# Routing 8,192 (token, expert) pairs in six units, each with its own rows sent at once

### What is the reference?

```python
def _L0_ffn_ref(x, Wr, br, W1, b1, W2, b2):
    ...
    logits = xf @ Wr + br
    topk_logits, topk_idx = jax.lax.top_k(logits, TOP_K)
    gates = jax.nn.softmax(topk_logits, axis=1)
    combine = jnp.zeros((T, E), xf.dtype).at[jnp.arange(T)[:, None], topk_idx].add(gates)
    ...
    for e in range(E):
        h = jax.nn.relu(xf @ W1[e] + b1[e])
        y = h @ W2[e] + b2[e]
        out = out + combine[:, e:e + 1] * y
...
h = h + _L0_ffn_ref(_layernorm(h, axis=-1), ...)
```

### Which lines change?

Routing is dealt in six units: chunks 0, 1, 2 and 3 alone, then 4 and 5, then 6 and 7. After each unit PE computes that unit's ranks and counts, DVE updates a running count, opens new pages where an expert's page is full (so an expert's pages need not be neighbours), computes the unit's slots, and POOL sends the unit's rows. ACT makes the normalised x straight into `S.xn`, in place of two DVE operations and a POOL copy for each chunk. The router's bias is a 65th row of its weights against a row of ones in `xT`, in place of a DVE addition; maximum and index are taken from PSUM.

```diff
-             (S.wr0[:, :], A["wr0"]), (S.br0[:, :], A["br0"].partition_broadcast(128)),
+             (S.wr0[0:D, :], A["wr0"]), (S.wr0[D:D + 1, :], A["br0"].rearrange("(o e) -> o e", o=1)),
 ...
+    UNITS = [(0, 1), (1, 1), (2, 1), (3, 1), (4, 2), (6, 2)]
+    NU = len(UNITS)
+    HALF = 63.5
 ...
-            def normed(c, r, reused):
-                x_st.start(dve, c)
-                if reused:
-
-                    dve.wait_ge(turned, c - 1)
-                    dve.wait_ge(kept, c - 1)
-                normalise(nc, S, x_st, xr[:, r, :, :], bass.ds(c * CH, CH))
-                x_st.mark("x")
-                x_st.end()
-
-            def chunk(c, r, before, after):
-
-                if before and after:
-                    normed(c + 1, 1 - r, True)
+            def choose(c, r):
                 st.start(dve, c)
-                tiles = bass.ds(c * CH, CH)
+                tiles = slice(c * CH, c * CH + CH)
                 dve.wait_ge(scored, c + 1)
-                st.do(V.tensor_tensor(logits[:, :, :], S.ps[2 + r][:, 0:CH * E0].rearrange("p (k e) -> p k e", e=E0),
-                                      bc(S.br0[:, :].unsqueeze(1), [128, CH, E0]), ALU.add))
-                st.mark("logits")
-                for k in range(CH):
-                    st.done(V.max(top[:, k, :], logits[:, k, :]))
+                for k in range(CH):
+                    st.done(V.max(top[:, k, :], S.ps[2 + r][:, E0 * k:E0 * k + E0]))
                 st.wait()
                 for k in range(CH):
-                    st.done(V.max_index(top_i[:, k, :], top[:, k, :], logits[:, k, :]))
+                    st.done(V.max_index(top_i[:, k, :], top[:, k, :], S.ps[2 + r][:, E0 * k:E0 * k + E0]))
+                st.mark("chosen")
                 st.done(V.tensor_tensor(S.gates[:, 1, tiles], top[:, :, 1], top[:, :, 0], ALU.subtract))
                 st.wait()
                 st.do(V.tensor_copy(top_f[:, :, :], top_i[:, :, 0:2]))
@@ -1227,57 +1221,77 @@
                                             bc(top_f[:, :, j:j + 1], [128, CH, E0]), ALU.is_equal))
                 st.wait()
                 st.do(V.tensor_tensor(both[:, tiles, :], hot[:, 0, tiles, :], hot[:, 1, tiles, :], ALU.add))
+                st.mark("marked")
 ...
+            def slots(u, first, chunks):
+                n = CH * chunks
+                q = slice(CH * first, CH * first + n)
+                now, then = held[:, u % 2, :], held[:, (u + 1) % 2, :]
+                wide = lambda a: bc(a.unsqueeze(1), [128, n, E0])
+                rk, jp, sm = rank[:, 0:n, :], jump[:, 0:n, :], slot_m[:, 0:n, :]
+                done, do, wait = sl.done, sl.do, sl.wait
+                done(V.tensor_tensor(over[:, :], count[:, :], now, ALU.subtract))
+                done(V.scalar_tensor_tensor(base[:, :], now, -HALF, page[:, :], ALU.add, ALU.add))
+                dve.wait_ge(ranked, u + 1)
+                wait()
+                done(V.tensor_tensor(count[:, :], count[:, :], S.ps[6 + u % 2][:, 0:E0], ALU.add))
+                wait()
+                done(V.tensor_tensor(rk, S.ps[4 + u % 2][:, 0:n * E0].rearrange("p (b e) -> p b e", e=E0), wide(over[:, :]), ALU.add))
+                sl.mark(("ranks taken", u))
+                done(V.tensor_scalar(turns[:, :], count[:, :], 1.0 / 128, ROUND, ALU.mult, ALU.add))
+                wait()
+                done(V.tensor_tensor(sm, rk, wide(base[:, :]), ALU.add))
+                do(V.tensor_scalar(then, turns[:, :], -ROUND, 128.0, ALU.add, ALU.mult))
+                do(V.tensor_tensor(added[:, :], then, now, ALU.subtract))
+                do(V.tensor_tensor_scan(ends[:, u, :], bc(one[:, :], [128, E0]), added[:, :],
+                                        0.0 if u == 0 else ends[:, u - 1, E0 - 1:E0], ALU.mult, ALU.add))
+                do(V.tensor_tensor(step[:, :], ends[:, u, :], then, ALU.subtract))
+                do(V.tensor_tensor(step[:, :], step[:, :], page[:, :], ALU.subtract))
+                done(V.scalar_tensor_tensor(jp, rk, HALF, wide(step[:, :]), ALU.is_ge, ALU.mult))
+                done(V.scalar_tensor_tensor(move[:, :], added[:, :], 0.0, step[:, :], ALU.is_gt, ALU.mult))
+                wait()
+                done(V.tensor_tensor(sm, sm, jp, ALU.add))
+                done(V.tensor_tensor(page[:, :], page[:, :], move[:, :], ALU.add))
+                wait()
+                for j in range(2):
+                    done(V.tensor_tensor(picked[:, j, 0:n, :], hot[:, j, q, :], sm, ALU.mult))
+                wait()
+                for j in range(2):
+                    done(V.reduce_sum(slot_f[:, j, q], picked[:, j, 0:n, :], AX.X))
+                wait()
+                do(V.tensor_copy(S.slot_u[:, :, q], slot_f[:, :, q]))
+                sl.mark(("slots", u))
 ...
+            sl.done(V.memset(count[:, :], HALF))
+            sl.done(V.memset(held[:, 0, :], 0.0))
+            sl.done(V.memset(page[:, :], 0.0))
+            sl.mark("set")
 ...
+            V.scalar_tensor_tensor(nmr[:, :], S.stat[:, :, 0], -1.0, S.rstd[:, :], ALU.mult, ALU.mult).then_inc(scaled, 1)
+            for u, (first, chunks) in enumerate(UNITS):
+                for c in range(first, first + chunks):
+                    choose(c, c % 2)
+                slots(u, first, chunks)
             sl.mark("routed")
 
+            do(V.tensor_tensor(first_slot[:, :], S.iota_part[:, :], first_slot[:, :], ALU.mult))
+            do(V.tensor_scalar(past[:, :, :], ends[:, :, :], first_slot[:, 0:1], None, ALU.is_le))
+            do(V.reduce_sum(passed[:, :], past[:, :, :], AX.X))
+            do(V.scalar_tensor_tensor(passed[:, :], passed[:, :], float(E0), passed[:, :], ALU.is_lt, ALU.mult))
+            do(V.reduce_sum(owner[:, :], passed[:, :], AX.X))
+            sl.mark("owner")
 ...
-            dve.wait_ge(counted, 1)
-            do(V.tensor_tensor_scan(before[:, :, :].rearrange("p e b -> p (e b)"), carry[:, :, :].rearrange("p e b -> p (e b)"),
-                                    S.bank[:, 4:8, :].rearrange("p n f -> p (n f)"), 0.0, ALU.mult, ALU.add))
-
-            do(V.tensor_scalar(n_tiles[:, :], before[:, :, B - 1], 1.0 / 128, 63.5 / 128, ALU.mult, ALU.add))
-            do(V.tensor_scalar(n_tiles[:, :], n_tiles[:, :], ROUND, None, ALU.add))
-            do(V.tensor_scalar(n_tiles[:, :], n_tiles[:, :], -ROUND, 128.0, ALU.add, ALU.mult))
-            do(V.tensor_tensor_scan(ends[:, :], bc(carry[:, 0, 1:2], [128, E0]),
-                                    n_tiles[:, :], 0.0, ALU.mult, ALU.add))
-            do(V.tensor_tensor(base[:, :], ends[:, :], n_tiles[:, :], ALU.subtract))
-            dve.wait_ge(counted, 2)
-
-
-            for n in range(NQ):
-                q = slice(QB * n, QB * n + QB)
-                do(V.tensor_tensor(before[:, :, q], before[:, :, q], bc(base[:, :].unsqueeze(2), [128, E0, QB]), ALU.add))
-                do(V.tensor_tensor(slot_m[:, q, :], S.ps[n][:, :].rearrange("p (b e) -> p b e", e=E0),
-                                   before[:, :, q].rearrange("p e b -> p b e"), ALU.add))
-                for c in range(2):
-                    sl.done(V.tensor_tensor(picked[:, c, q, :], hot[:, c, q, :], slot_m[:, q, :], ALU.mult))
-                sl.wait()
-                for c in range(2):
-                    sl.done(V.reduce_sum(slot_f[:, c, q], picked[:, c, q, :], AX.X))
-                sl.wait()
-                do(V.tensor_copy(S.slot_u[:, :, q], slot_f[:, :, q]))
-                sl.mark(("slots", n))
 ...
-            def keep(c, r, before, after):
-                x_st.after(pool, "x", c)
-                nc.gpsimd.tensor_copy(S.xn[:, bass.ds(c * CH, CH), :], xr[:, r, :, :]).then_inc(kept, 1)
-            all_chunks(pool, keep)
-            pool.wait_ge(kept, NCH)
-            for b in range(B):
-                if b % QB == 0:
-                    sl.after(pool, ("slots", b // QB))
-                for c in range(2):
-                    nc.gpsimd.indirect_dma_start(A["slot_x"], bass.IndirectOffsetOnAxis(ap=S.slot_u[:, c, b:b + 1], axis=0),
-                                                 S.xn[:, b, :], None).then_inc(scattered[c], 16)
-            for c in range(2):
-                pool.wait_ge(scattered[c], 16 * B)
+            for u, (first, chunks) in enumerate(UNITS):
+                sl.after(pool, ("slots", u))
+                for b in range(first * CH, (first + chunks) * CH):
+                    for j in range(2):
+                        nc.gpsimd.indirect_dma_start(A["slot_x"], bass.IndirectOffsetOnAxis(ap=S.slot_u[:, j, b:b + 1], axis=0),
+                                                     S.xn[:, b, :], None).then_inc(scattered[j], 16)
+            for j in range(2):
 ...
+            def turn_x(c, r):
+                pe.wait_ge(normed, c + 1)
+                if c >= 2:
+                    pe.wait_ge(xT_copied, c - 1)
+                for k in range(CH):
+                    last = nc.tensor.transpose(S.ps[r][0:D, T * k:T * k + T], S.xn[:, c * CH + k, :], S.ident[:, :])
```

(145 more changed lines are left out.)

### What did one profiled run look like?

The page is one execution under the profiler, slowest core; times in us unless marked ns, Lnnn a source line. Parts: engine busy times, 40 slices in busy tenths (PEclk is TensorE's granted clock), DMA queues, the critical chain, the costliest instruction groups (busy, mean ns, idle before and its releaser), DMA issues. The chain is left out here.

```text
span 793.1 us, 12067 instructions
## 1 busy us (share of the span) xinstructions
PE 499.1 (63%) x4134; PEld 362.1 (46%) x4135; DVE 489.7 (62%) x1515; ACT 230.4 (29%) x394; POOL 245.9 (31%) x335
## 2 busy tenths in 40 slices
PE   0698599100089374073008999846677666999997
PEld 0366477100067251062007998323444343677676
DVE  5687533599949797931025555135888873567666
ACT  0221132760033111010002343023345444544441
POOL 1121221485500000677724442466654100000000
PEclk9999999655579555555558999876688998999999
DMA  4143000000000620000013554101110000000000
GB/s 166 34 119 139 1 1 1 0 0 0 0 1 2 129 87 0 19 26 26 25 27 79 121 113 95 22 19 23 21 20 17 2 2 1 1 14 7 7 14 14
DMA packets 58122, 27.69 MB, mean 35 GB/s; under 512 B 48298, under 2 KB 55178, under 8 KB 57293
## 3 DMA queue, kind: packets, MB, share of 16 engines
q1 hardware_dynamic: 37070, 18.53, 8.8%
q10 hardware_dynamic: 16896, 4.20, 2.4%
q0 software_dynamic: 4096, 4.20, 2.1%
HBM read 15.37 MB, written 11.54 MB: 34 GB/s over the span
## 5 line engine op out<-in xcount | busy, mean ns | idle before, releaser
L1314 POOL DMA_INDIRECT slot_x<-xn,slot_u x64 | 63.9, 998 | 41.1 <-DVE before L1264 21.9
L1732 POOL DMA_INDIRECT yg<-slot_y,slot_u x64 | 61.7, 964 | 29.9 <-issue 18.2
L2126 PE MATMUL banks<-w,hid 128*128 128x64 f32 x512 | 63.9, 278 | 0.0
L2126 PEld LDWEIGHTS banks<-w,hid 128*128 128x128 f32 x512 | 59.6, 191 | 7.2 <-issue 7.2
L2014 DVE TENSOR_TENSOR parts<-banks,share 128x512 f32<-128x512 f32 x32 | 34.3, 1073 | 35.1 <-PE banks L2126 35.1
L1035 PE MATMUL banks<-ident,qk_rows 128*128 128x128 f32 x32 | 6.1, 323 | 74.5 <-PEq L764 74.5
L2186 ACT ACTIVATE hid<-banks,b 128x512 f32<-128x512 f32 x64 | 40.4, 684 | 35.9 <-PE banks L2117 35.9
L1555 POOL COPY w1e<-w 65x128 f32 x128 | 32.9, 305 | 52.6 <-PE banks L1450 39.2
L1441 PE MATMUL banks<-ident,xs 128*64 128x128 f32 x128 | 17.9, 285 | 48.3 <-DVE xsT L1541 48.3
L1477 ACT ACTIVATE xsT<-banks 64x512 f32<-64x512 f32 x32 | 17.4, 585 | 86.6 <-PE banks L1441 86.6
L1523 DVE COPY w2e<-w 128x64 f32 x128 | 20.4, 219 | 33.4 <-PE banks L1461 29.8
(11 more groups left out here) (370 smaller groups left out, 1247.9 us busy)
## 6 DMA issues: line engine op xcount, KB each, us to landing
slot_x<-zeros SPq DMA_DIRECT2D x4, 1024.0 KB, 7.0
xs<-slot_x SPq DMA_DIRECT2D x32, 128.0 KB, 2.4
slot_y<-ys ACTq DMA_DIRECT2D x32, 128.0 KB, 1.9
x_bc<-in_x SPq DMA_DIRECT2D x1, 2048.0 KB
w<-in_w SPq DMA_DIRECT2D x1, 2048.0 KB
idx_bc<-idx_scratch SPq DMA_DIRECT2D x1, 1024.0 KB, 4.7
slot_x<-xn,slot_u POOLq DMA_INDIRECT x64, 2.1
yg<-slot_y,slot_u POOLq DMA_INDIRECT x64
```

The source lines that it names most:

```text
L1314: nc.gpsimd.indirect_dma_start(A["slot_x"], bass.IndirectOffsetOnAxis(ap=S.slot_u[:, c, b:b + 1], axis=0), S.xn[:, b, :], None).then_inc(s ...
L1732: nc.gpsimd.indirect_dma_start(yg[:, j, b, :], None, A["slot_y"], bass.IndirectOffsetOnAxis(ap=S.slot_u[:, j, b:b + 1], axis=0)).then_inc( ...
L2126: last = M(y_bank(k)[:, D * e:D * e + D], hid[:, r, e, T * k:T * k + T], S.w2_1[:, e, :], start=False, stop=(e == E1 - 1))
```

### How long did it take before?

| | |
|---|---|
| median of 3 runs | 794.41 us (794.31 to 794.79) |
| the profiled execution | 794.87 us, span 793.1 us |
| PE, PEld, DVE busy | 499.1 us (63%), 362.1 us (46%), 489.7 us (62%) |
| ACT, POOL busy | 230.4 us (29%), 245.9 us (31%) |
| L1314 POOL, 64 indirect DMAs to `slot_x` | 63.9 us busy, 998 ns each |
| L1214, the first chunk's logits on DVE | start at 272.31 us |
| L1344 PE, counts, 4 products of 512 columns, bf16 | 3.6 us |
| L1348 PE, ranks, 3 products of 512 columns, bf16 | 1.5 us |
| L1364 PE, `comb` loop, 64 products | 14.7 us |
| L1314, idle of POOL ahead of them, in this stage | 41.1 us |

### Did it help?

Run time went down by 3.5%.

The changed kernel takes 767.33 us (median of 4 runs, 763.41 to 768.26), the kernel before 794.36 us beside it (median of 4, 792.92 to 794.79). The ratio is 0.9653 with a 95% interval of 0.9617 to 0.9690: 27 us less. The profiled execution took 768.26 us, and its span is 766.5 us against 793.1 us.

A forecast was written before the change was run, and what follows sets the result against it. POOL's 64 sends were taken to bound the routing stage; sent early, last slots at 352, plus 3, 31 and 1 to 2 us, end it at about 387.5 instead of 410.5, 23 us less: 771.5 us, range 765 to 781.

The forecast's parts named there:

- The cause, sending while routing: Routing stage: POOL's 64 indirect DMAs, one per 1.30 us, set the end; the change starts them after the first chunk.
- A new tail, the bias loop: Routing stage's end: DVE's second-bias loop starts after the last slots and ends the stage at about 387.5, not 410.5: 23 us less.
- the last unit's 16 sends: POOL after the last slots at 352: 16 sends left, 21 us plus 7 to the stage's end, at 380.
- the pacemaker: Routing stage: DVE would set the pace, with units of 10.8 and 18 us, close to POOL's 10.4 and 20.8.
- DVE's time per unit: Routing on DVE: choice, wait for PE's counts and slots take 10.8 us for one chunk, 18 for two; last slots at 352.
- The stages behind: Stages after routing: they do the same work on as many pages.
- The way to slower: Routing stage: sends and DVE's small operations delay each other, units take 1.4 times as long, kernel 803 us; chance of slower 0.04.

### Why was the prediction right, and where a term was off?

The prediction was 771.5 us, in a range of 765 to 781; measured were 767.33 against 794.36 us, a ratio of 0.9653 (0.9617 to 0.9690). The kernel is faster because POOL's 64 sends now run beside the routing: with the sends alone held back to the end of routing it takes 819.76 us.

**The cause, sending while routing: right.** The claim was that 64 sends of 1.3 us each set the end of the stage, and that starting them after the first chunk lets them run beside the routing. They now start at 282.6 us in place of 320.5, and the stage lasts 114.8 us in place of 145.9. Holding the sends back to the end of routing, with all else kept, made the stage 168.5 us long and the kernel 819.76 us, 2.8% slower than before. So early sends are worth 53.6 us of the stage; the heavier routing costs the rest of it back: the last slots come 80 us into the stage, where the first came 55 us into it before. The lighter preparation alone (x normalised on ACT, the bias as a row, maximum and index from PSUM) gave 787.25 us and a stage 7.2 us shorter; routing in six units with the old preparation gave 769.05 us and a stage 24.7 us shorter (121.2 us). The two parts make 31.9 us together, near the 31.1 measured.

**A new tail, the bias loop: right.** It was forecast that DVE can begin the loop of the second bias only after the last slots, and that the loop, not the sends, then ends the stage, about 34 us behind the last slots. It ends at 379.14 us, 34.0 us behind the cast of the last slots at 345.10, and the next stage starts 0.5 us later. The forecast that the sends alone would end the stage 6 to 7 us sooner was too wide: with three of the loop's four turns left out the stage was only 2.9 us shorter, since the last send was then its limit. The sum let POOL send the last unit's 16 sends as soon as their slots were there; but POOL was still at the unit before, and the first of them left 4.8 us behind the slots. DVE was not the pacemaker of every unit either: a one-chunk unit took it 9.8 us, less than POOL's eight sends (10.4 us), and POOL waited for slots only twice. With routing dealt in four units of two chunks the sends become the limit in place of the loop, and the stage keeps its length (115.4 us; 766.65 us for the kernel).

**DVE's time per unit: mis-sized.** The sum had 10.8 us for a unit of one chunk and 18 for one of two (its terms add up to 10.7 and 17.9); they measured 9.8 and 16.8. For two chunks the wait for PE's counts, from the end of the marks to the first addition, was 3.0 us and not 3.7, and the slots took 7.6 us and not 8.4; for one chunk 1.2 and not 2, and 5.4 and not 5.8. Over four and two units that is some 6.4 us: the last slots were ready at 345.3 us and not at 352. With 1 us less at the stage's end the next stage started at 379.6 and not at 387.5, and the stage came to 31.1 us less where 23 was forecast.

**The stages behind: mis-sized the other way.** They were taken as unchanged. In the profile of the changed kernel PE's granted clock fell from 1.00 to 0.50 (1.2 GHz) at about 751.8 us, with PE busy without a gap; 44 products then took 10.4 us of PE where 46 took 5.8 before at full clock, and the last stretch of the kernel cost 19.0 us in place of 14.1. That gives back 4.9 of the 31.1 us; 31.1 - 4.9, and 0.4 us gained elsewhere, make the 26.6 us that the span lost. Both misses together put the time 4 us under the forecast.

**The way to slower did not happen.** It needed sends and DVE's small operations to hold each other up until units take 1.4 times as long. DVE took 63.0 us from the first slots to the last with sends beside it, and 62.4 with the sends held back; the sends kept their mean of 998 ns (971 when held back, behind the routing).

Open: whether the fall of the clock at the end belongs to the change. The profiles of the changed kernel and of five variants with a part of the change showed it while PE was busy, 8 to 16 us before their end. In the one profile of the kernel before the clock stayed at 1.00 to its last product and fell only behind it (0.85 over the last 2.4 us), where it costs nothing. That kernel measured 791.6 to 800.2 us in 14 further runs, and those have no trace of that stretch, so whether it sometimes pays for the fall too is not shown.

### What carries over to other kernels?

When many DMA issues of fixed cost on one engine set the end of a stage, look for the first moment at which some of them could go, and accept more work on the other engines to get there: here about 25 us more routing bought 54 us of overlap. Then ask at once what else stood in the shadow of those issues; the loop that cost nothing became the end of the stage, and from there on two chains of nearly the same length bound it, so that shortening only one (23 us of the loop, or 6 us of the slots) gave 2.9 us and nothing.

A change that takes time off one engine is worth what that engine's wait does not already hide: normalising on ACT and adding the bias on PE took 1.4 us per chunk from DVE in steady state, but only 6.3 us from the stage over eight chunks.

### What was not expected of the hardware?

**The stage's end behind indirect sends.** Where the last send was the limit, the next stage's first load was issued 7.9 us after that send: 402.6 to 410.5 in the kernel before, 368.20 to 376.09 with one turn of the bias loop, 371.9 to 379.8 with four units, and 424.4 to 432.3 with the sends held back. The DMA view of the changed kernel, 369 to 380 us, gives 2.1 us from issue to landing for its last sends:

```profile
slot_x<-xn,slot_u POOLq DMA_INDIRECT x2, 2.1
```

So some 5.8 us pass after the data has landed; behind DVE's last instruction it was 0.5 us. What POOL does in them was not tried.

The Trainium skill, page "DMA: Bandwidth & Descriptors", section "Anatomy of one DMA — SWDGE (gpsimd) path", gives such a DMA a fixed cost of about 2.0 us and the bytes over 436 GB/s beside it; for 32 KB a send that is an estimate of 2.1 us by that page. The trace agrees with it for the landing, 2.1 us; the end of the stage comes 5.8 us later still.

**The clock fell while PE was busy.** The windows view of the changed kernel, 2 us stretches:

```profile
748.00:750.00 2.00, 2.00 (x17) 1.71 (x17) 1.54 (x3) 0.00 (x0) 0.00 (x0) 1.00 0.00 0
750.00:752.00 2.00, 2.00 (x15) 1.71 (x15) 1.38 (x2) 0.00 (x0) 0.00 (x0) 0.91 0.26 66
752.00:754.00 2.00, 2.00 (x11) 1.84 (x10) 0.79 (x2) 0.00 (x0) 0.00 (x0) 0.50 0.02 4
```

PE was busy for 2.00 of 2.00 us in each (the ends of products are modelled), and the granted clock went from 1.00 (2.4 GHz) to 0.50 (1.2 GHz). What made it fall is not shown. A rise in the same profile, behind the routing stage:

```profile
389.00:394.00 5.00, 4.76 (x24) 4.27 (x23) 2.00 (x10) 0.70 (x2) 2.45 (x10) 0.57 0.02 5
394.00:399.00 5.00, 4.96 (x45) 4.97 (x45) 3.02 (x11) 1.81 (x5) 1.85 (x8) 1.00 0.47 105
```

The Trainium skill, page "TensorE: Matmul & The Clock Gate", section "What's actually happening", has the clock throttled by default and released by activity. The trace agrees with it for the rise, where the clock went from 0.50 to 1.00 with PE busy for 4.76 of 5.00 us; but the fall at 751.8 us came with PE busy throughout, and there the measurement decides.
